# Mixture-of-experts stage: second raw buffer for w2, w1 renewed in halves, rows taken inside the up product

## The diff under test

Raw `w2` gets two buffers. Its split moves from the start of a step to the step's end (for expert 0, ahead of the first rows). The split of `w1` is cut into two halves, each behind two of the four Gelu banks. The row transposes and `take_rows` stand between the two halves of an up product. The loads are issued expert by expert, both matrices of expert 1 behind the store of the routing weights.

```diff
--- before.py
+++ after.py
@@ -96,7 +96,7 @@
         KT = big[:, 3072:3072 + GROUPS * B * KEYS].rearrange("p (g n) -> p g n", g=GROUPS)
         o3 = 2 * KBN
         KTr = KB[:, o3:o3 + 2 * GROUPS * B * KEYS].rearrange("p (s g n) -> p s g n", s=2, g=GROUPS)
-        wraw2 = big[:, W1:WB]
+        wraw2 = big[:, 0:2 * W2].rearrange("p (e w) -> p e w", e=2)
         pr = sb("pr", [P, 2, HEADS, 32])
         half = sb("half", [P, 4, 64])
         fold = sb("fold", [P, 2, HEADS, 32])
@@ -327,24 +327,28 @@
             sp.wait_ge(t_psum, 5 * TILES)
             sp.wait_ge(fold_made, 5 * TILES)
             sp.wait_ge(pv_psum, TILES)
-            sp.dma_start(wraw1[:, 0, :], wexp[0, :, 0:W1]).then_inc(w1_loaded, 16)
-            for e in range(E):
-                if e == 1:
-
-                    sp.wait_ge(wts_made, 1)
-                    sp.dma_start(rows[0:TOK, D:D + 2].rearrange("(t p) c -> p t c", p=P), wts[:, :, :],
-                                 allow_slow_non_contiguous=True).then_inc(wts_stored, 16)
-
-                    for u in range(2):
-                        sp.wait_ge(xg_loaded[u], 32)
+
+            def load_expert(e):
+
+                if e >= 2:
+                    sp.wait_ge(w1_lo, NP1 * (e - 1))
                 if e:
-                    sp.wait_ge(w2_lo, e)
-                sp.dma_start(wraw2, wexp[e, :, W1:WB]).then_inc(w2_loaded, 16)
-                if e + 1 < E:
-                    sp.wait_ge(w1_loaded, 16 * (e + 1))
-                    if e:
-                        sp.wait_ge(w1_lo, NP1 * e)
-                    sp.dma_start(wraw1[:, (e + 1) % 2, :], wexp[e + 1, :, 0:W1]).then_inc(w1_loaded, 16)
+                    sp.wait_ge(w1_loaded, 16 * e)
+                sp.dma_start(wraw1[:, e % 2, :], wexp[e, :, 0:W1]).then_inc(w1_loaded, 16)
+                if e >= 2:
+                    sp.wait_ge(w2_lo, e - 1)
+                if e:
+                    sp.wait_ge(w2_loaded, 16 * e)
+                sp.dma_start(wraw2[:, e % 2, :], wexp[e, :, W1:WB]).then_inc(w2_loaded, 16)
+            load_expert(0)
+            sp.wait_ge(wts_made, 1)
+            sp.dma_start(rows[0:TOK, D:D + 2].rearrange("(t p) c -> p t c", p=P), wts[:, :, :],
+                         allow_slow_non_contiguous=True).then_inc(wts_stored, 16)
+            load_expert(1)
+            for u in range(2):
+                sp.wait_ge(xg_loaded[u], 32)
+            for e in range(2, E):
+                load_expert(e)
 
         @block.gpsimd
         def _(pool):
@@ -604,25 +608,28 @@
             act.wait_ge(r_shift, 2)
             act.activation(r_e2[:, :], r_s[:, :], ACT.Exp).then_inc(r_exp, 1)
 
-            def split_w1(e):
+            def raw(w, e, cols):
+                return w[:, e % 2, cols] if isinstance(e, int) else w[:, bass.ds(e % 2, 1), cols].squeeze(1)
+
+            def split_w1(e, h):
 
                 act.wait_ge(w1_loaded, 16 * e + 16)
-                for cols in PARTS1:
-                    src = wraw1[:, e % 2, cols] if isinstance(e, int) else wraw1[:, bass.ds(e % 2, 1), cols].squeeze(1)
-                    act.activation(ws1[:, 0, cols], src, ACT.Copy).then_inc(w1_hi, 1)
+                for cols in PARTS1[2 * h:2 * h + 2]:
+                    act.activation(ws1[:, 0, cols], raw(wraw1, e, cols), ACT.Copy).then_inc(w1_hi, 1)
 
             def split_w2(e, par):
 
                 act.wait_ge(w2_loaded, 16 * e + 16)
                 dst = ws2[:, par, 0, :] if isinstance(par, int) else ws2[:, bass.ds(par, 1), 0, :].squeeze(1)
-                act.activation(dst, wraw2, ACT.Copy).then_inc(w2_hi, 1)
-            split_w1(0)
-
-            def gelu(s, u):
+                act.activation(dst, raw(wraw2, e, slice(0, W2)), ACT.Copy).then_inc(w2_hi, 1)
+            for h in range(2):
+                split_w1(0, h)
+
+            def gelu(s, u, banks):
 
                 if not isinstance(s, int) or s >= 2:
                     act.wait_ge(down_psum, 2 * (s - 1))
-                for b in range(4):
+                for b in banks:
                     act.wait_ge(up_psum, 4 * s + b + 1)
                     if not isinstance(s, int) or s >= 1:
                         act.wait_ge(hidT_lo, 4 * s + b - 3)
@@ -646,22 +653,25 @@
             act.wait_ge(pairs_made, 1)
             read_used(act)
             to_split = act.value_load(table(t_split, 0), min_val=0, max_val=E * E - 1)
-            gelu(0, 0)
-            with act.If(to_split > 0):
-                split_w1(to_split % E)
+            for h in range(2):
+                gelu(0, 0, (2 * h, 2 * h + 1))
+                with act.If(to_split > 0):
+                    split_w1(to_split % E, h)
 
             def pair(s, u, i, has):
                 if has(1):
                     to_split = act.value_load(table(t_split, s + 1), min_val=0, max_val=E * E - 1)
+                    for h in range(2):
+                        with if_used(act, s + 1):
+                            gelu(s + 1, (u + 1) % 4, (2 * h, 2 * h + 1))
+                        with act.If(to_split % E > 0):
+                            split_w1(to_split % E, h)
+                for h in range(2):
+                    scale_low(s, u, h)
+                if has(1):
                     with act.If(to_split >= E):
                         e = to_split // E
                         split_w2(e, e % 2)
-                    with if_used(act, s + 1):
-                        gelu(s + 1, (u + 1) % 4)
-                    with act.If(to_split % E > 0):
-                        split_w1(to_split % E)
-                for h in range(2):
-                    scale_low(s, u, h)
             ff_pairs(act, pair)
 
         @block.vector
@@ -939,12 +949,15 @@
 
             dve.tensor_copy(t_used[:, :], r_p[0:1, 1, 3 + E:4 + E]).then_inc(pairs_made, 1)
 
-            def split_w1(e):
-
-                for n, cols in enumerate(PARTS1):
+            def raw(w, e, cols):
+                return w[:, e % 2, cols] if isinstance(e, int) else w[:, bass.ds(e % 2, 1), cols].squeeze(1)
+
+            def split_w1(e, h):
+
+                for n in range(2 * h, 2 * h + 2):
+                    cols = PARTS1[n]
                     dve.wait_ge(w1_hi, NP1 * e + n + 1)
-                    src = wraw1[:, e % 2, cols] if isinstance(e, int) else wraw1[:, bass.ds(e % 2, 1), cols].squeeze(1)
-                    dve.tensor_tensor(ws1[:, 1, cols], src, ws1[:, 0, cols].bitcast(fp32),
+                    dve.tensor_tensor(ws1[:, 1, cols], raw(wraw1, e, cols), ws1[:, 0, cols].bitcast(fp32),
                                       ALU.subtract).then_inc(w1_lo, 1)
 
             def split_w2(e, par):
@@ -952,7 +965,7 @@
                 dve.wait_ge(w2_hi, e + 1)
                 hi, lo = (ws2[:, par, k, :] if isinstance(par, int) else ws2[:, bass.ds(par, 1), k, :].squeeze(1)
                           for k in range(2))
-                dve.tensor_tensor(lo, wraw2, hi.bitcast(fp32), ALU.subtract).then_inc(w2_lo, 1)
+                dve.tensor_tensor(lo, raw(wraw2, e, slice(0, W2)), hi.bitcast(fp32), ALU.subtract).then_inc(w2_lo, 1)
 
 
             dve.wait_ge(codes_psum, 1)
@@ -964,7 +977,9 @@
             then(dve.scalar_tensor_tensor(tok_i[:, :], t_a[:, :], -1.0, t_b[:, :], ALU.add, ALU.add))
             then(dve.tensor_scalar(t_k[:, :, 0], code, 0.0, None, ALU.is_gt))
             then(dve.tensor_scalar(t_k[:, :, 1], code, 0.0, None, ALU.is_lt))
-            split_w1(0)
+            for h in range(2):
+                split_w1(0, h)
+            split_w2(0, 0)
 
             def columns(a, s):
                 return a[:, 2 * s:2 * s + 2] if isinstance(s, int) else a[:, bass.ds(2 * s, 2)]
@@ -992,9 +1007,9 @@
                 dve.wait_ge(wr1, s + 1)
                 dve.tensor_tensor(wrow[:, u, :, 3], wrow[:, u, :, 0], wrow[:, u, :, 1], ALU.add).then_inc(wrow_made, 1)
 
-            def low_part(s, u):
-
-                for b in range(4):
+            def low_part(s, u, banks):
+
+                for b in banks:
                     js = slice(2 * b, 2 * b + 2)
                     dve.wait_ge(hid_made, 4 * s + b + 1)
                     dve.tensor_tensor(hidT[u % 2][:, 1, js, :], hid[:, b, :].rearrange("p (j n) -> p j n", j=2),
@@ -1002,31 +1017,34 @@
             take_rows(0, 0, True)
             read_used(dve)
             to_split = dve.value_load(table(t_split, 0), min_val=0, max_val=E * E - 1)
-            take_rows(1, 1, True)
-            with dve.If(to_split > 0):
-                split_w1(to_split % E)
-            low_part(0, 0)
-            split_w2(0, 0)
+            for h in range(2):
+                low_part(0, 0, (2 * h, 2 * h + 1))
+                with dve.If(to_split > 0):
+                    split_w1(to_split % E, h)
+                if h == 0:
+                    take_rows(1, 1, True)
 
             def pair(s, u, i, has):
                 if has(1):
                     to_split = dve.value_load(table(t_split, s + 1), min_val=0, max_val=E * E - 1)
-                    with dve.If(to_split >= E):
```

(40 more changed lines are left out.)

## What the kernel has to compute

```python
x = x + attention(layernorm(x), ctx)          # 2048 tokens of 256
probs = softmax(einsum('bsd,ed->bse', layernorm(x), router_w))
vals, idx = top_k(probs, 2)                   # 2 of 8 experts for each token
for eid in range(8):
    w = sum(where(idx == eid, vals, 0), -1)
    h = gelu(x_flat @ w1[eid].T, approximate=False)   # 256 -> 1024
    out = out + w[:, None] * (h @ w2[eid].T)          # 1024 -> 256
```

## The kernel as it stood

| | |
|---|---|
| Time of the kernel, median of 3 runs (range) | 494.94 us (491.33 to 496.16) |
| The profiled execution: its own time, its span | 496.31 us, 493.9 us |
| TensorE busy (weight loads beside it) | 426.4 us, 86% (376.9 us, 76%) |
| VectorE, ScalarE, GpSimd busy | 328.7 us (67%), 258.1 us (52%), 255.7 us (52%) |
| Mean granted TensorE clock of the execution | 0.936 of full speed |

### One profiled run, no edit

One profiled execution on the slowest core, in us unless ns is written; L12 is line 12 of the kernel. 1 busy time (PEld: TensorE's weight loads), 2 busy tenths in 40 slices (PEclk: granted clock), 3 DMA queues, 4 the chain that ended last, 5 costly groups with the idle time before them and its releaser, 6 DMA issues.

```text
span 493.9 us, 11097 instructions
## 1 busy us (share of the span) xinstructions
PE 426.4 (86%) x3421; PEld 376.9 (76%) x3422; DVE 328.7 (67%) x701; ACT 258.1 (52%) x509; POOL 255.7 (52%) x302
## 2 busy tenths in 40 slices
PE   6678999999999999506774999999999999999950
PEld 3467988888888887303673999999999999999940
DVE  0678999999999998489175564654447875854310
ACT  1555776676676666240225554654447774744410
POOL 2579778877877887301310344535444545553231
PEclk7989999999999999855888999999999999999995
DMA  7310111111111111270226363363322675232121
GB/s 231 111 65 36 64 54 65 65 74 53 53 64 53 64 70 39 58 242 8 58 70 251 86 186 61 55 214 47 52 43 43 209 216 128 43 53 44 23 32 16
DMA packets 24484, 41.94 MB, mean 85 GB/s; under 512 B 5953, under 2 KB 19137, under 8 KB 22401
## 3 DMA queue, kind: packets, MB, share of 16 engines
q1 hardware_dynamic: 13664, 28.68, 16.4%
q0 software_dynamic: 7296, 10.01, 12.2%
q10 hardware_dynamic: 3488, 2.83, 1.8%
HBM read 25.75 MB, written 9.45 MB: 71 GB/s over the span
## 4 chain that ended last, share of the span: by engine, by line
PE 70%; DVE 10%; issue 7%; DMA 5%; POOL 4%; ACT 2%; DVEq 0%; ACTq 0%; POOLq 0%; SPq 0%
PE ps_s L1255 21%; PE ps_t L1272 12%; PE ps_s L1101 10%; PE ps_t L1116 6%; PE ps_t L1275 6%; PE ps_a L1134 3%; PE ps_c L1151 3%; PE ps_a L1057 2%; DMA result<-big,rowtok 2%; PE ps_a L1129 2%; PE ps_c L1238 2%; PE ps_c L1163 1%; PE ps_c L1157 1%; DMA big<-in_wexp 1%; POOL half L389 1%
## 5 line engine op out<-in xcount | busy, mean ns | idle before, releaser
L484 POOL DMA_INDIRECT result<-big,rowtok x38 | 63.9, 1681 | 127.0 <-DMA result<-big,rowtok 73.7
L1255 PE MATMUL ps_s<-xgT,KB 128*128 128x256 f32 x912 | 115.2, 287 | 11.8 <-DVE xgT L984 8.5
L1255 PEld LDWEIGHTS ps_s<-xgT,KB 128*128 128x128 f32 x912 | 112.5, 195 | 14.5 <-issue 8.7
L1101 PE MATMUL ps_s<-KB 128*128 (+1 forms) x384 | 71.6, 323 | 9.4 <-DVE VP L746 3.2
L1101 PEld LDWEIGHTS ps_s<-KB 128*128 128x128 f32 x384 | 56.5, 192 | 14.2 <-issue 7.4
L452 POOL DMA_INDIRECT big<-rows,gtok x38 | 41.5, 1092 | 44.4 <-DVE gtok L963 24.0
L560 ACT ACTIVATE VP<-ps_t 128x512 f32<-128x512 f32 x80 | 47.5, 599 | 21.5 <-PE ps_t L1116 19.7
L1272 PE MATMUL ps_t<-KB,HTb 128*128 x160 | 56.7, 395 | 0.0
L389 POOL TENSOR_TENSOR half<-big 128x256 f32<-128x256 f32 x64 | 47.5, 742 | 15.9 <-ACT big L552 15.6
L639 ACT ACTIVATE big<-ps_t,wrow 128x256 f32<-128x256 f32 x38 | 18.0, 478 | 67.4 <-PE ps_t L1275 66.8
L757 DVE TENSOR_REDUCE mx<-ps_s 128x4 f32<-128x616 f32 x64 | 50.5, 790 | 3.2 <-PE ps_s L1101 3.2
(11 more groups left out here) (159 smaller groups left out, 777.8 us busy)
## 6 DMA issues: line engine op xcount, KB each, us to landing
VP<-in_wexp SPq DMA_DIRECT2D x8, 1024.0 KB, 7.3
big<-in_wexp SPq DMA_DIRECT2D x8, 1024.0 KB, 5.2
VP<-VP SPq DMA_DIRECT2D x16, 384.0 KB, 2.7
result<-x SPq DMA_DIRECT2D x16, 128.0 KB, 1.7
rows<-xn SPq DMA_DIRECT2D x16, 128.0 KB, 2.2
XS<-in_x ACTq DMA_DIRECT2D x1, 1536.0 KB, 12.1
big<-rows,gtok POOLq DMA_INDIRECT x38, 2.9
result<-big,rowtok POOLq DMA_INDIRECT x38, 3.9
```

Source lines behind the costliest of these rows:

```text
L484: pool.indirect_dma_start(out, bass.IndirectOffsetOnAxis(rowtok[:, u, h:h + 1], 0), ys[:, 2 * (u % 2) + h, :], None, compute_op=ALU.add).t ...
L1101: last = mm(ps_s[q % 2][:, j, 0:2 * KEYS].rearrange("p (h k) -> p h k", h=2), a[:, u, g, :], rhs, start=k == 0, stop=k == 2)
L1255: last = mm(ps_s[j // 4][:, j // 2 % 2, (j % 2) * PAIR:(j % 2 + 1) * PAIR], w1[:, w, k, j * P:(j + 1) * P], xgT[:, u % 2, a, k, :], start= ...
```

## Expected

The prediction took TensorE to bound the kernel from 285 us on, with gains only before; 1.8 + 6.7 + 1.7 = 10.2 us off 494.9 us gave 484.7 us, with 481 to 489.5 us eight times in ten.

## On the chip

New time over old: 0.9744, so faster.

The changed kernel takes 482.31 us (median of 10 runs, 480.49 to 491.74), the kernel before 495.07 us in the runs beside it (491.33 to 497.19). The ratio is 0.9744, with a 95% interval of 0.9709 to 0.9779: 12.8 us less. Two of the ten executions, of 489.9 and 491.74 us, ran at a lower granted clock (0.939, against 0.943 to 0.951 in the others), and the ratio leaves them out.

What follows compares the result with a forecast made beforehand.

Steps and rivals of the forecast that it cites:

- The first gap: Up product of step 1: its 3.33 us wait for the whole next `w1` loses 1.8 us by halves; about 1.5 us stay.
- The second gap: Up product of step 2: its whole 6.72 us wait for rows goes, with two buffers and the split at step's end.
- The lower clock behind the second gap: Product of step 2, 7.40 us at clock 0.83 against 5.72 us for a later one: 1.7 us come back.
- from 285 us on TensorE is busy all the time: Expert steps from 285 us on: TensorE always busy at full clock, so other engines' gains there shorten nothing.
- The rival: Seven expert changes: each down product waits some 2 us for the `w2` split, giving back 14 us, 498 us; no separate chance.

## Looking back

### Why the prediction was right, and where a step of it failed

The forecast was 484.7 us, from 481 to 489.5 us; measured were 482.3 us, 12.8 us less than before where 10.2 us had been forecast. The main cause of the gain is that the load of expert 1's `w2` starts early enough: the up product of step 2 then no longer waits 6.72 us for its rows. With only the low split of expert 0's `w2` moved ahead of the first rows, one instruction, the kernel of before takes 484.9 us against 495.2 us, which is 10.3 us of the 12.8 us (9.1 to 13.1 us by the interval of that ratio).

- The first gap, a wait of 3.33 us of step 1's up product for the whole next `w1`, was to lose 1.8 us by renewing `w1` in halves. Right, and for the reason given: the wait fell to 1.51 us, and what remains is the wait for the product's rows. With `w1` renewed whole, the changed kernel waited 3.19 us and took 485.7 us. That is 3.4 us more than the change as a whole, twice the 1.7 us by which the wait grew; in that trace the clock fell behind the longer wait, and the first half of the product took 4.63 us instead of 3.06 us.
- The second gap, the wait of 6.72 us of step 2's up product, was to go as a whole. The size was right, the attribution wrong. The prediction gave it to two buffers together with the split of `w2` at the end of a step. The split's new place is not needed for it: with two raw buffers alone (487.1 us) and with the early split of expert 0 alone (484.9 us) the splits stood at the start of a step, and at most 0.4 us of the wait was left.
- The lower clock behind the second gap was to give back 1.7 us. Right: steps 2 to 3 went from 13.36 to 11.71 us.
- The prediction held that from 285 us on TensorE is busy all the time, so that nothing that other engines gain there shortens the run. This step failed. Steps 3 to 18 went from 175.98 to 174.42 us. The prediction had read one window, 285 to 305 us, as busy for 20.00 of 20 us; from 285 to 470 us TensorE's weight loads stood idle five times, 1.6 us in all, and in the changed kernel not once. In all five places the up product began 0.28 or 0.29 us after VectorE had taken its rows, and VectorE had renewed `w1` just before. In the longest, the four low parts of `w1` took 2.49 us, the rows were ready at 388.93 us and the product began at 389.21 us. The changed kernel takes the rows ahead of the second half of that work, and from step 2 on they are ready at least 2.6 us before the product that needs them. So the rows' new place on VectorE evened these steps, as far as the runs go: with the split of `w2` put back to the start of a step and a single buffer, with `w1` renewed whole, and with TensorE's transposes put back, each in turn, no product of the later steps waited for rows that VectorE had to take; VectorE's order alone was not put back.
- On reading a busy TensorE: the Trainium skill, in "Perfetto Trace Analysis" under "Identifying the Most-Contended Engine", says that matmul busy time is not a good measure of how close TensorE is to its limit, because matmuls are pipelined, and sends the reader to the weight loads' busy share beside the share of peak arithmetic. The trace agrees: over expert changes, from 384 to 404 us, the matmuls read 19.72 of 20 us where the weight loads read 18.01 us, against 20.00 and 19.02 us from 284 to 304 us.
- The up products of steps 0 and 1 had no term in the sum. They took 7.43 and 7.18 us before, and 3.07 + 3.05 and 3.06 + 3.05 us after, 1.3 and 1.1 us less, since the clock stayed at 1.00. For step 1 the shorter wait is the likely reason. For step 0 it is hardly the change: that product waited 1.51 us in all eight kernels traced, and the clock fell in three and not in five, with kernels near the old one and near the new one on both sides.
- The forecast fell 2.6 us short. The 1.6 us of the later steps and the 1.1 us of step 1's product come to about that in the traces, but the two traces differ by more than the medians (16.0 against 12.8 us), so that the fit is in part luck.
- The rival, down products that wait for the split of `w2`, 498 us: it did not come. The low part ended at 262.68 us, 0.85 us ahead of the first down product that needs it. The room is small, and a relative of the rival is real: with one raw buffer and the split at the end of a step the kernel took 499.9 us, because `w1` is loaded behind `w2` and ScalarE waited 9.13 us for it. With the split back at the start one buffer gave 484.3 us, 2.0 us over the changed kernel, and the intervals of the two ratios overlap (0.9732 to 0.9847, and 0.9709 to 0.9779). So the second buffer is what the end-of-step split needs, and not what closed the gap.
- The row transposes in the middle of the up product on TensorE gave nothing measurable: with them behind the whole product, and VectorE's order as in the change, it took 482.9 us.

What stays open: why the kernel with one buffer and the split at the start waited for gathered rows (2.4 us of the weight loads' time in the later steps; the longest wait was for rows asked for at 279.25 and 280.57 us, behind the loads of `w2` and `w1` at 277.51 and 277.95 us, but no run shows that the loads held them up), what VectorE's new order is worth alone, and how much of the 1.3 us of step 0 is in the medians.

### What to carry to other kernels

When a load comes late, follow the chain back to what frees its buffer before adding a buffer: moving the one instruction that frees it may give most of the gain. Where an instruction that frees a buffer is moved later, look at everything queued behind the next load, and not at that load alone. To see whether a busy TensorE is full, time one turn of the loop against the shortest turn, and look at the waits of the weight loads: from 285 to 470 us the matmuls showed one wait of 0.3 us, the weight loads five of 0.2 to 0.6 us. Read a rival experiment by the same rows: subtracting the matmuls' waits alone (1.5 us where the weight loads had 2.4 us) would have named the wrong cause here.

### What the runs showed of the hardware

The granted clock is no fixed function of the wait just before. The up product of step 0 waited 1.51 us in all eight traces. In three of them the clock fell to its lower level (0.50, that is 1.2 of 2.4 GHz) during the product, and the product took 7.4 to 7.7 us; in five it stayed at 1.00, and the product took 5.9 to 6.1 us. In the three, TensorE had also waited longest for the first gathered rows ahead of it (1.44, 1.83 and 2.10 us, against 1.16 to 1.42 us), but 1.44 and 1.42 us lie too close to say that this decided it. After a wait of 3.2 to 3.3 us at step 1 the clock fell in three kernels (7.2 to 8.4 us for the product) and stayed in the fourth (5.93 us); after 1.75 us or less it stayed in all four. The Trainium skill, in "TensorE: Matmul & The Clock Gate" under "Part 1: The HAM clock gate", describes an activity monitor that is not reset when a kernel starts, so that the point of a change shifts from run to run. The traces agree as far as they go: the same wait of 3.33 us was followed by products of 5.93, 7.18 and 8.38 us.
